# A decoder layer on one core: the weights of the cross-attention loaded and split inside the self-attention

**Profile.** One profiled execution on the slowest core, in us unless ns is written; L12 is line 12 of the kernel. 1 busy time (PEld: TensorE's weight loads), 2 busy tenths in 40 slices (PEclk: granted clock), 3 DMA queues, 4 the chain that ended last, 5 costly groups with the idle time before them and its releaser, 6 DMA issues. The chain is left out here.

```text
span 1041.7 us, 19653 instructions
## 1 busy us (share of the span) xinstructions
PE 850.3 (82%) x6200; PEld 688.9 (66%) x6201; DVE 663.6 (64%) x1508; ACT 464.5 (45%) x1035; POOL 368.3 (35%) x403
## 2 busy tenths in 40 slices
PE   3488887887888782799999995798996999999881
PEld 2355555555555442788888884577885999987771
DVE  5367767776777621666666662477742777766877
ACT  1125665665556672355555542324531555442220
POOL 4333233423342001444444431005775000017885
PEclk9669999999999885999999998799998999999996
DMA  2887999998998717555555411315744455534443
GB/s 70 221 196 179 225 255 245 220 238 217 250 217 204 194 36 150 81 123 122 114 118 119 107 62 61 126 41 176 258 146 137 152 172 172 161 124 148 130 125 111
DMA packets 193874, 161.57 MB, mean 155 GB/s; under 512 B 82448, under 2 KB 179344, under 8 KB 190736
## 3 DMA queue, kind: packets, MB, share of 16 engines
q1 hardware_dynamic: 177168, 133.45, 50.5%
q0 software_dynamic: 6144, 16.79, 5.0%
q10 hardware_dynamic: 10496, 10.49, 3.4%
HBM read 80.86 MB, written 75.37 MB: 150 GB/s over the span
## 5 line engine op out<-in xcount | busy, mean ns | idle before, releaser
L573 DVE TENSOR_REDUCE neg_m<-ps_s 128x2 f32<-128x512 f32 x256 | 169.1, 688 | 43.5 <-PE ps_s L329 43.3
L463 ACT ACTIVATE probs<-ps_t 128x512 f32<-128x512 f32 x256 | 147.0, 597 | 80.1 <-PE ps_t L335 75.8
L329 PE MATMUL ps_s<-k_stack,q_stack 48*128 48x256 f32 x512 | 120.4, 339 | 55.4 <-DVE neg_m L573 41.5
L329 PEld LDWEIGHTS ps_s<-k_stack,q_stack 48*128 48x128 f32 x512 | 77.7, 199 | 112.5 <-DVE neg_m L573 55.9
L106 PE MATMUL ps_f<-xg,w_sgu 128*128 128x512 f32 x576 | 143.6, 401 | 6.1 <-DMA xg<-x2T_parts 5.5
L106 PEld LDWEIGHTS ps_f<-xg,w_sgu 128*128 128x128 f32 x576 | 108.2, 194 | 27.4 <-DMA xg<-x2T_parts 5.7
L335 PE MATMUL ps_t<-q_stack,k_stack 49*128 49x256 f32 x512 | 119.3, 334 | 2.7 <-ACT probs L463 2.7
L1798 POOL DMA_INDIRECT w_gu<-expert_outputs,pos x64 | 64.9, 1015 | 152.5 <-DMA expert_outputs<-low 134.6
L106 PE MATMUL ps_g<-w_qkv,x_hl 128*128 128x512 f32 (+1 forms) x384 | 89.6, 383 | 18.4 <-DVE w_qkv L499 11.3
L1787 POOL DMA_INDIRECT expert_rows<-x_all,pos x64 | 68.8, 1076 | 77.5 <-DVE pos L1625 58.3
L1361 PE MATMUL ps_f<-w_sdn,hid_hl 128*128 128x256 f32 x576 | 79.3, 289 | 18.6 <-DVE hid_hl L1666 9.5
(11 more groups left out here) (180 smaller groups left out, 1678.5 us busy)
## 6 DMA issues: line engine op xcount, KB each, us to landing
stacks<-q_hl SPq DMA_DIRECT2D x48, 256.0 KB, 2.7
stacks<-k_hl SPq DMA_DIRECT2D x48, 256.0 KB, 3.3
q_stack<-stacks SPq DMA_DIRECT2D x32, 384.0 KB, 6.4
k_stack<-stacks SPq DMA_DIRECT2D x32, 384.0 KB, 9.8
expert_rows<-no_rows ACTq DMA_DIRECT2D x16, 640.0 KB, 5.8
low<-expert_rows SPq DMA_DIRECT2D x79, 128.0 KB, 2.1
expert_outputs<-low SPq DMA_DIRECT2D x79, 128.0 KB, 1.8
heads_out<-o_sb SPq DMA_DIRECT2D x32, 256.0 KB, 9.7
```

What stands on the lines that cost most here:

```text
L329: by_query = pe.matmul(ps_s[n % 2][:, k * N:(k + 1) * N], q[q_rows, slab, k * P:(k + 1) * P], kk[q_rows, slab, :], start=True, stop=True)
L463: act.activation(probs[:, n % RING], ps_t[n % 2].rearrange("p (t q) -> p t q", t=TT), ACT.Exp).then_inc(exp_done, 1)
L573: dve.tensor_reduce(neg_m[c][:, :, row], ps_s[n % 2].rearrange("p (t k) -> p t k", t=TT), AX.X, ALU.max, negate=True).then_inc(max_done, 1)
```

**Timings so far.**

| | us |
|---|---|
| time, median of 3 runs | 1051.36 |
| lowest and highest | 1043.55, 1058.09 |
| the profiled execution's own time | 1043.47 |
| span of the profiled execution | 1041.7 |
| its cross-attention's first DMA issue | 397.03 |
| its first matmul of the cross-attention | 407.42 |

**Reference program.**

```python
x = _layernorm(x + self_attention(x))            # 16 heads of width 16, rotary positions
x = _layernorm(x + xattn(x, ctx_1024))           # one head of width 256
x = _layernorm(x + ffn(x))                       # shared expert + top 2 of 16 experts

def xattn(x, context):
    q = einsum('bsd,ed->bse', x, Wq) + bq
    k = einsum('btd,ed->bte', context, Wk) + bk
    v = einsum('btd,ed->bte', context, Wv) + bv
    attn = softmax(einsum('bse,bte->bst', q, k) / 16)
    return einsum('bst,bte->bse', attn, v)
```

**Change tried.**

`w_cross`, a tensor of 2 x 2048 fp32r values per partition, is allocated once, outside the blocks. The four weight matrices become pieces 9 to 12 of the self-attention, in the order keys, values, queries, router (the router's piece has 256 columns). SP issues them at the end of steps 11 to 14, ACT casts them in steps 12 to 15, POOL makes the low parts there. For the queries' piece the scale 1/16 is applied by ACT within the cast and by POOL in one more instruction, into `s_raw`. In the cross-attention the four loads, ACT's four casts and DVE's four subtractions are gone. PE's wait for the tables moves from ahead of XK to just ahead of PJ; its wait for the split weights is gone. In the back end, `xg` lies in `w_cross` instead of memory of its own.

```diff
-        GU_PIECES, S_PIECES, S_FIRST = KC * 3, KC * 3 + FC // 2, 2
+        GU_PIECES, SHARED_PIECES, S_FIRST = KC * 3, KC * 3 + FC // 2, 2
+        S_PIECES = SHARED_PIECES + len(CROSS)
+        SCALED = SHARED_PIECES + CROSS.index("WqT")
...
+            return a[CROSS[j - SHARED_PIECES]].rearrange("(c p) n -> p c n", p=P)
...
-                    raw = s_raw[j % 2][:]
-                    sp.dma_start(raw if j < GU_PIECES else raw.rearrange("p (f n) -> p f n", f=2), shared_source(j)
-                                 ).then_inc(s_in[j % 2], 16)
+                    sp.dma_start(piece_raw(j), piece_source(j)).then_inc(s_in[j % 2], 16)
...
-                        act.copy(shared_part(0, j), s_raw[j % 2][:]).then_inc(s_hi, 1)
+                        if j == SCALED:
+                            act.activation(piece_part(0, j), s_raw[j % 2][:], ACT.Identity, scale=SCALE).then_inc(s_hi, 1)
+                        else:
+                            act.copy(piece_part(0, j), s_raw[j % 2][:, 0:columns_of(j)]).then_inc(s_hi, 1)
...
+                    if j == SCALED:
+                        pool.tensor_scalar(raw, raw, SCALE, None, ALU.mult).then_inc(s_scaled, 1)
+                        pool.wait_ge(s_scaled, 1)
+                    pool.tensor_tensor(piece_part(1, j), raw, piece_part(0, j).bitcast(F32), ALU.subtract).then_inc(s_lo, 1)
...
-                    for name, dst, raw in staged:
-                        sp.dma_start(raw, a[name].rearrange("(c p) n -> p c n", p=P)).then_inc(weights_in, 16)
                     load(i + 1)
...
-                    if s.static and s.n == 0:
-                        pe.wait_ge(weights_lo, len(staged))
-                        pe.wait_ge(tables_in, 5 * 16)
                     pe.wait_ge(c_lo, s.n + 1)
...
                     pe.wait_ge(read[bank["AT"]], use(i - 1, "AT"))
+                    if s.static and s.n == 0:
+                        pe.wait_ge(tables_in, 5 * 16)
...
-                if i.static and i.n == -1:
-                    split_weights()
...
-        xg = [sb(f"xg{p}", [2, KC, GROUP], F32R) for p in range(2)]
+        xg = [w_cross[:, p].rearrange("p (r c t) -> p r c t", r=2, c=KC) for p in range(2)]
```

More of the change, by code:

```diff
@@ L33 @@
 RING = 8
+CROSS = ("WkT", "WvT", "WqT", "routerT")
+CROSS_COLS = 4 * 2 * D
 EPS = 1e-5
@@ L113, in apart, with self_attention @@
     eng.sem_inc(met, 1)
-def self_attention(nc, a, heads_dram, stacks_dram, ident, expert_rows, w_sgu, w_sdn, low):
+def self_attention(nc, a, heads_dram, stacks_dram, ident, expert_rows, w_sgu, w_sdn, w_cross, low):
     pipe = Pipeline(-2, 2, 2, NB + 1, [("MT1", 1, -1), ("QK0", 0, 2), ("QK1", 1, 2), ("V", 0, 2), ("MT0", 1, 0),
@@ L636, in sem, with weights @@
             return ctx.enter_context(nc.semaphore(name))
+        def weights(n, cols):
+            return w_cross[:, :, KC * D * n:KC * D * n + KC * cols].rearrange("p r (c n) -> p r c n", c=KC)
+        w_xk, w_xv, w_xq, w_rt = (weights(n, P if name == "routerT" else D) for n, name in enumerate(CROSS))
         w_pj = sb("w_pj", [KC, D])
[L640 to L644, removed]
         pj_b = sb("pj_b", [D])
@@ L859, in context_hi @@
                 act.copy(c_hl[b.par][:, 0], cT[b.par][:]).then_inc(c_hi, 1)
-            def split_weights():
-                act.wait_ge(weights_in, 16 * len(staged))
-                for name, dst, raw in staged:
-                    if name == "WqT":
-                        act.activation(dst[:, 0], raw, ACT.Identity, scale=SCALE).then_inc(weights_hi, 1)
-                    else:
-                        act.copy(dst[:, 0], raw).then_inc(weights_hi, 1)
             def step(i):
                 s, b, r = i, i - 1, i - 2
-                if i.static and i.n == -1:
-                    split_weights()
                 if (i + 1).inside():
@@ L961, in heads_normed @@
                 last.then_inc(att_done, 1)
-            def split_weights():
-                for n, (name, dst, raw) in enumerate(staged):
-                    dve.wait_ge(weights_hi, n + 1)
-                    hi = dst[:, 0].bitcast(F32)
-                    if name == "WqT":
-                        dve.scalar_tensor_tensor(out=dst[:, 1], in0=raw, scalar=SCALE, in1=hi, op0=ALU.mult, op1=ALU.subtract
-                                                 ).then_inc(weights_lo, 1)
-                    else:
-                        dve.tensor_tensor(dst[:, 1], raw, hi, ALU.subtract).then_inc(weights_lo, 1)
             def step(i):
@@ L1082, in _, with back_end @@
             pipe.steps(pool, step)
-def back_end(nc, a, logits, x2_all, x2T_hl, w_sgu, w_sdn, low, xs, ys, out, ident):
+def back_end(nc, a, logits, x2_all, x2T_hl, w_sgu, w_sdn, w_cross, low, xs, ys, out, ident):
     GROUP = 512
@@ L1834, in layer @@
         w_sdn = sb("w_sdn", [2, FC, D], F32R)
-        self_attention(nc, a, heads, stacks, ident, xs, w_sgu, w_sdn, low)
+        w_cross = sb("w_cross", [2, CROSS_COLS], F32R)
+        self_attention(nc, a, heads, stacks, ident, xs, w_sgu, w_sdn, w_cross, low)
         logits = sb("logits", [TILES, NR])
         x2_all = sb("x2_all", [TILES, D])
-        cross_attention(nc, a, heads, x2_all, x2T_hl, logits, ident)
-        back_end(nc, a, logits, x2_all, x2T_hl, w_sgu, w_sdn, low, xs, ys, out, ident)
+        cross_attention(nc, a, heads, x2_all, x2T_hl, logits, ident, w_cross)
+        back_end(nc, a, logits, x2_all, x2T_hl, w_sgu, w_sdn, w_cross, low, xs, ys, out, ident)
 def host_arrays(v):
```

32 lines of the change are left out of this document (17 added, 15 removed).

**Outcome.** Faster: a run takes 0.69% less time than it did.

The changed kernel took 1044.86 us, the median of 20 runs (1035.78 to 1054.43). The kernel before took 1050.58 beside it (20 runs, 1043.55 to 1058.09). The ratio is 0.9931, with a 95% interval of 0.9903 to 0.9960: faster by 4 to 10 us, and within 2%. The ratios in this document leave out executions more than 1.5% above their kernel's fastest; medians and ranges hold all of them. The profiled execution took 1040.68, of which the span is 1038.9; before it was 1043.47 and 1041.7. Two later comparisons of the same kernel gave 1.0003 [0.9959, 1.0048] and 0.9955 [0.9915, 0.9995]. Weighted by the inverse square of their half-widths, the three give 0.9953, give or take 0.002: some 5 us, between 3 and 7. The forecast was 3.8.

A forecast was written before the change was run, and what follows sets the result against it. The seam was taken as bound by load latency, with DMA engines busy through most of the self-attention. Terms -4.2 + 0 + 0 + 0 + 0.4 = -3.8 us turn the median 1051.36 into 1047.6; 8-in-10 range 1040 to 1056.

The forecast's parts named there:

- The shift: At the seam, everything behind the four removed weight loads moves up by 2.9 us.
- the upper bound of 3.1: At the seam, the shift of the landings lies between 2.0 and 3.1 us.
- PJ starts with the last table: At the seam, PJ waits for the last table and starts at 409.1 instead of 414.76.
- the addition waits for nothing but DVE's heads of batch 1: At the seam, DVE's addition follows its heads of batch 1, at 413.4 instead of 417.68: a gain of 4.2 us.
- are kept to the end: Behind the seam, nothing in the steady steps is touched, so the whole 4.2 us gain remains.
- The rival that DVE stays the bound: At the seam, late heads or POOL contention cut the gain to 3.1 or 3.3, sum -1.8 to -2.9; chance 0.2.
- Steps 12 and 13: In the self-attention, the keys' and values' pieces cost 0, with steps of 20.4 us.
- In step 14 the wait: In the self-attention, ACT waits some 2.5 us for the late queries' piece, landing 6.0 after issue; costed at 0.
- One of my own signs of being wrong: In the self-attention, the forecast is wrong if a step of 12 to 14 takes 23 us.
- the stand of 4.18 us ahead of step 15: In the self-attention, PE's wait for a DMA before step 15, taken to cover step 14's slip, so costed at 0.
- the clock, which the forecast had only as a rival: Before step 15 or at the seam, PE keeps or regains full clock; sum -5 to -8 us; chance 0.1.
- The router's cast: In step 15 of the self-attention, ACT's cast of the router's piece is charged at 0.4 us.

The follow-up runs named there:

- e4_tables_before_keys: The changed kernel with PE's wait for the five tables put back ahead of XK; ratio to the kernel before 0.9954.
- after_third: The changed kernel, unedited, run and profiled once more beside the kernel with all three further edits; ratio to the kernel before 0.9955.
- e1: The kernel before plus the pieces in the self-attention, never read, with the old seam's loads and splits kept; ratio to before 0.9948, repeat 0.9988.
- after_again: The changed kernel, unedited, run and profiled again; ratio to the kernel before 1.0003.
- e10: The changed kernel with pieces two steps earlier, tables loaded in step 16 and the last three expert-row clears late; ratio to before 0.9845, median 1033.52 us.
- e3: The kernel before with only w_cross allocated outside the blocks and xg lying in it; ratio to before 1.0027.
- e6: The changed kernel with the five tables also loaded in step 16 of the self-attention, into free space of low; ratio to before 0.9979.
- e5: The changed kernel with the whole train of pieces two steps earlier, none left for step 14; ratio to before 0.9974.

**Why the prediction was right.**

**The seam, step by step.** The shift was taken as 2.9 us. From SP's first issue to the heads of batch 0 it was 9.18 and is 6.24: 2.94. For the heads of batch 1 it is 18.16 - 14.95 = 3.2, for the tables 14.96 - 11.69 = 3.3; the upper bound of 3.1 was a little low. XK runs directly behind the transpose; PJ starts with the last table, at 409.22 (409.1 predicted); the addition waits for nothing but DVE's heads of batch 1, at 413.78 (413.4). The first issue itself came at 397.42, 0.4 later than before, so that the gain counted from it is 4.29 to the addition against 4.2 predicted, and 4.37 to the transpose. This is not one lucky trace: the seam took 25.57, 24.01, 23.84 and 26.51 us in the four kernels of the table with the loads in it, and 21.20, 19.64, 21.53 and 21.32 in the four with the change's seam. The means differ by 4.1, and by 3.6 at the eighth cast into `x_hl`. So the forecast had the seam right up to x1, and its sentence that the 4.2 us "are kept to the end" wrong by some 0.5 to 0.9 us.

Two terms inside were off and cancelled or were covered. PJ took 3.75 us instead of 2.81 and ended at 412.97, still ahead of the end of DVE's heads: before, the clock came back inside PJ, at 416.6, and after, only behind it, at 413.7; and DVE's multiplications took 1.10, not 0.76, beside POOL's subtraction at 411.97. The rival that DVE stays the bound saw the right place: the contention cost 0.3 here and 1.1 in e4_tables_before_keys, where it did not bind.

**The self-attention.** Steps 12 and 13 were free, as forecast. In step 14 the wait was mis-sized: 5.44 us, not 2.5, as the piece took 8.9 us from its issue at 340.81, not 6.0. (In after_third it took 5.1 and the wait was 2.77, so both sizes occur.) One of my own signs of being wrong came true: step 14 took 23.06 us, and 23 was the limit I had set. Its price was still small, as the stand of 4.18 us ahead of step 15 went away: I had set it at 0, and steps 14 and 15 together lost 1.1 us in the profiled pair. The tail shows only 0.2 (77.0 against 76.76) because the clock gave 0.9 back in the last outputs, which is luck of that execution: in e1 the last outputs took 1.93 us, as before. In the times of e1's 24 runs the price is +0.2 ± 1.1. Cover by idle time alone would have left 1.9 us to pay (6.05 less 4.18). That it was 1.1 I put down to the clock, which the forecast had only as a rival: it was at 0.50 for 13.6 us before and for 10.2 after, 2.1 of these while PE stood. This is read from one pair, and in after_again the same kernel had the clock at 0.50 to the end of the stage. The router's cast took the 0.40 us it was charged, with no wait (367.22).

**The sum.** -3.8 was forecast. The profiled pair differs by 2.8 (1043.47 - 1040.68), where 3.8 were forecast for it too. The medians differ by 5.7 (1050.58 - 1044.86), the ratio gives 7.2 and its interval begins at 4.2; the pooled value is 5 ± 2 and the one at equal clock about 3.2. The forecast lies just outside the interval of the first ratio and inside the two others. That the median also fell within the range of 1040 to 1056 says little, since the median of the kernel before lies in it as well. The remainder of the first comparison I put down to the share of executions whose clock comes back in the tail. That is argued from the line above, not shown, since those runs have no traces.

**What was missed.** The prediction took the spread of 14.5 us as given. In the profiles the largest part of it comes from one place, the tail, at 76 to 92 us; that the other runs differ there too is likely from their mean clocks, but they have no traces. In before, PE stands ahead of step 15, its clock halves, and it is back in 14 us; in other executions, after's two repeats among them, not before the stage ends. The tail is 76 to 78 us where the clock comes back at about 358 to 372, 81 to 86 where at 378, and 83 to 85 or (with a piece in step 14 as well) 89 to 92 where not. This was readable beforehand in one part: the windows of before show 0.50 from 364 to 372 although PE is busy for 7.62 of 8 us. It moves an execution by more than the whole change.

**What stays open.** Why the clock comes back in one execution and not in the next. The length of the stand does not decide it: it came back behind 6.05, 4.18 and 3.20 us, and not behind 6.28, 3.90, 2.64 and 2.10. Nor does PE's busy share behind it (3.62 of 4 us where it did, 9.23 of 10 where it did not). A kernel with no stand there at all was not reached. How much of e10's gain is seam (some 7 us by the table) and how much is clock is open for the same reason, and so is why step 11 is late in some executions.

**What to carry to other kernels.**

When loads are moved away from a seam, shift every landing behind them by the same amount and ask which one is used last: here DVE's heads of the next batch turned 5.7 us into 4.2. Price a wait by what it leaves behind too: two kernels with the same idle time differ by 8 us if the clock comes back in one and not in the other, so look at the granted clock in windows behind each stand before you trust a difference of one profiled execution. And if a median moves by more than the mechanism in the trace allows, set each run's time against its mean clock first.

**What the runs showed of the hardware.**

- In stands of PE of 2.1 to 6.3 us, or as they ended, its granted clock went from 1.00 to 0.50, that is from 2.4 to 1.2 GHz. It was back 5 to 30 us behind the stand (e3: 5, e6: 29) or not until the stage's end (47 us on in e10, 62 in after_third), with PE busy for 85% to 92% of the windows shown of e5 and e10. In after and before, where it came back, PE was busy for 90% to 96% of the windows at 0.50.
- It fell behind less, too: at 389.3 in before, as PE began to wait for 1.17 us.
- The same kernel's runs differ by up to 23 us (1035.66 to 1058.56 in 99 runs of before), and the mean clock accounts for most of it: 5.7 us of standard deviation, 1.9 with the clock taken out.
- A load of 256 KB during the self-attention landed after about 6 or about 9 us (the pieces of `in_shared_guT`: median 6.0; the queries': 8.9 in after, 5.1 in after_third). The dear one came at a DMA share of 0.95 to 1.02, but the share alone does not set it: in after_third it was 1.02 from 340 to 344 as well, and then 0.62.
- Two multiplications on DVE took 0.76 us alone, 1.10 with part of a subtraction on POOL beside them and 1.85 with the whole of it.
